# Two heads of a pair as two half-height matmuls, with one maximum for both

**Profile.** How to read it: one execution, slowest core, us unless ns; L and a number is a source line. 1 busy time by engine, 2 the same in 40 slices (tenths; PEclk the granted TensorE clock), 3 DMA queues, 4 the chain that set the end, 5 groups by cost and what they waited for, 6 DMA issues and landing times.

```text
span 915.0 us, 15748 instructions
## 1 busy us (share of the span) xinstructions
PE 824.5 (90%) x4909; PEld 538.3 (59%) x4909; DVE 648.0 (71%) x1378; ACT 471.6 (52%) x781; POOL 543.4 (59%) x617
## 2 busy tenths in 40 slices
PE   4896997998898899998999979899989999899996
PEld 3685763554454445454544535355568887788885
DVE  6785995898887787898877938855544566565646
ACT  3452324665555555565556655566753443466641
POOL 7994432397867875789787796855050534243434
PEclk9999998999999999999999989899999999999998
DMA  6469579434237882343963112131479901233318
GB/s 224 148 185 252 198 133 145 116 88 130 75 116 143 170 205 84 100 138 94 206 138 122 70 36 76 53 100 53 157 237 225 251 14 64 85 109 103 101 44 267
DMA packets 98604, 120.25 MB, mean 131 GB/s; under 512 B 15607, under 2 KB 79162, under 8 KB 97338
## 3 DMA queue, kind: packets, MB, share of 16 engines
q1 hardware_dynamic: 95118, 110.84, 45.2%
q0 software_dynamic: 3408, 8.43, 2.7%
HBM read 57.66 MB, written 61.71 MB: 130 GB/s over the span
## 4 chain that ended last, share of the span: by engine, by line
PE 38%; issue 24%; POOL 21%; DMA 6%; DVE 6%; ACT 2%; SPq 2%; POOLq 0%; DVEq 0%; ACTq 0%
POOL qkp L991 6%; PE mx L1842 4%; PE o L1953 4%; PE st L1937 4%; POOL avp L1028 3%; POOL avp L1010 2%; DMA ain<-sa 2%; PE pg L2044 2%; DMA sa<-qksb 2%; PE pu L2033 1%; POOL mraw L1049 1%; PE pg L2045 1%; PE pg L2046 1%; ACT pt L1253 1%; POOL aout L1028 1%
## 5 line engine op out<-in xcount | busy, mean ns | idle before, releaser
L1253 ACT ACTIVATE pt<-st 128x1024 f32<-128x1024 f32 (+3 forms) x320 | 274.5, 894 | 166.7 <-PE st L1937 91.5
L1457 DVE TENSOR_REDUCE mxp<-mx 128x1 f32<-128x512 f32 (+1 forms) x468 | 288.1, 662 | 83.3 <-PE mx L1842 62.9
L1842 PE MATMUL mx<-ks,qs 128*128 128x512 f32 (+3 forms) x640 | 228.9, 411 | 9.0 <-DVE mxp L1457 6.2
L1937 PE MATMUL st<-qs,ks 128*128 128x512 f32 (+3 forms) x640 | 196.6, 392 | 27.8 <-ACT pt L1253 21.8
L1842 PEld LDWEIGHTS mx<-ks,qs 128*128 128x128 f32 x640 | 114.4, 192 | 140.3 <-DVE mxp L1457 82.0
L1953 PE MATMUL o<-pt,v 128*17 128x512 f32 (+3 forms) x1280 | 154.7, 557 | 0.0
L1937 PEld LDWEIGHTS st<-qs,ks 128*128 128x128 f32 x640 | 113.6, 195 | 63.4 <-ACT pt L1253 42.0
L1010 POOL TENSOR_TENSOR avp<-aexp,ain 128x256 f32<-128x256 f32 (+1 forms) x64 | 79.9, 1281 | 73.0 <-ACT aexp L1284 73.0
L991 POOL TENSOR_TENSOR qkp<-ain 128x256 f32<-128x256 f32 (+1 forms) x64 | 97.3, 1554 | 18.9 <-DMA ain<-sa 18.9
L1028 POOL TENSOR_TENSOR avp<-avp 128x128 f32<-128x128 f32 (+2 forms) x144 | 92.9, 675 | 0.0
L1116 POOL DMA_INDIRECT yrows<-xin,rows x39 | 38.2, 981 | 70.2 <-ACT xin L1336 70.2
(11 more groups left out here) (252 smaller groups left out, 1589.1 us busy)
## 6 DMA issues: line engine op xcount, KB each, us to landing
hrows<-pad SPq DMA_DIRECT2D x17, 1032.0 KB, 8.9
mraw<-wmoe SPq DMA_DIRECT2D x17, 384.0 KB, 4.2
wsp<-mhi SPq DMA_DIRECT2D x17, 384.0 KB, 6.7
wsp<-mraw SPq DMA_DIRECT2D x17, 384.0 KB, 6.5
ain<-sa SPq DMA_DIRECT2D x16, 384.0 KB, 3.1
rows<-hrows SPq DMA_DIRECT2D x39, 129.0 KB, 2.1
qs<-sq SPq DMA_DIRECT2D x18, 256.0 KB
ks<-sq SPq DMA_DIRECT2D x18, 256.0 KB
```

Of the source, the lines that this page charges most:

```text
L1253: act.activation(pt[:, s % 2, pr, :, off:CH], st[pr][:, :, off:CH], ACT.Exp).then_inc(exped, 1)
L1457: dve.tensor_reduce(mxp[:, u % 2, r, pairs[0]:pairs[-1] + 1, e, k0 // CH], bank[:, 0:w * len(pairs)].rearrange("p (s k) -> p s k", k=w), A ...
L1842: last = pe.matmul(bank[:, n * w:(n + 1) * w], qs[g % 2][:, pair, e, q0:q0 + P], ks[g % 2][:, pair, k0:k0 + w], start=n == 0, stop=not dia ...
L1937: last = pe.matmul(st[pr][:, e, off:CH], ks[g % 2][:, pr, kb * P:(kb + 1) * P], qs[g % 2][:, pr, e, c * CH + off:(c + 1) * CH], start=True ...
```

**Timings so far.**

- median of 3 runs: 911.85 us (909.61 to 921.23)
- profiled execution: 916.83 us, span 915.0 us
- TensorE matmul busy: 824.5 us (90%)
- VectorE busy: 648.0 us (71%)
- ScalarE busy: 471.6 us (52%)
- GpSimd busy: 543.4 us (59%)
- granted TensorE clock, mean: 0.964

**Task.**

```
xn = layernorm(x)                                  # x: 2048 tokens x 256
x + mix_over_heads(xn) + block(xn)
# mix_over_heads: per token a causal 16 x 16 softmax over the heads
# block: causal self-attention over the 2048 tokens, then a mixture of experts
def block(x):
    q, k, v = rope(rms(x) @ wq + bq), ...          # 16 heads of 16
    scores = einsum('bqhd,bkhd->bhqk', q, k) / 4   # causal mask
    ctx = softmax(scores) @ v
    x = x + ctx @ wo
    h = rms(x); top 2 of 8 experts + shared expert
    return x + (routed + shared)
```

**Change tried.** The heads of a pair go into row halves: one in rows 0 to 49, the other in rows 64 to 113, of one query stack without copies and zeros. A score matmul or piece then reads only its half of the rows (50 or 48), and those of the two heads follow each other into different banks. A maximum piece now covers both heads in a pair of banks with a single VectorE reduction of up to 1,024 numbers. There are two such pairs (four banks) in place of three single ones, and a transpose that shares them takes up a whole pair. Scores have three single banks in place of two pairs, and an exponential reads one head (512 numbers) where it read two (1,024). The VectorE instruction that added the mask while it took the maximum is gone; the mask comes from TensorE in all diagonal pieces. The clearing of the query stacks is gone too, and the second stack is loaded earlier.

```diff
-                for pairs in ([[0, 1]] if 2 * w <= CH else [[0], [1]]):
-                    for e in range(2):
-                        out.append((u, r, pairs, e, b * CH, w, diagonal))
+                    out.append((u, r, pairs, b * CH, w, diagonal))
...
-        mx = [ps(f"mx{i}", [P, CH], F32, p2) for i in range(3)]
-        st = [ps(f"st{i}", [P, 2, CH], F32, p2) for i in range(2)]
+        mxw = [ps(f"mx{i}", [P, 2, CH], F32, p2) for i in range(2)]
+        mx = [w[:, 0, :] for w in mxw]
+        st = [ps(f"st{i}", [P, CH], F32, p2) for i in range(3)]
...
-            pool.memset(qs[0][:, :, :, :].bitcast(F32), 0.0).then_inc(q_zero[0], 1)
...
-                act.wait_ge(st_ready, 2 * s + pr + 1)
-                act.activation(pt[:, s % 2, pr, :, off:CH], st[pr][:, :, off:CH], ACT.Exp).then_inc(exped, 1)
+                for e in range(2):
+                    n = 4 * s + 2 * pr + e
+                    act.wait_ge(st_ready, n + 1)
+                    act.activation(pt[:, s % 2, pr, e, off:CH], st[n % 3][:, off:CH], ACT.Exp).then_inc(exped, 1)
...
-                if i >= AHEAD and diagonal and len(pairs) == 1:
-                    dve.tensor_tensor_reduce(bank[:, 0:w], bank[:, 0:w], mmaxw[:, CH - w:CH], 1.0, 3.0 * NEG, ALU.add, ALU.max,
-                                             mxp[:, u % 2, r, pairs[0]:pairs[0] + 1, e, k0 // CH]).then_inc(mx_read, 1)
-                else:
-                    dve.tensor_reduce(mxp[:, u % 2, r, pairs[0]:pairs[-1] + 1, e, k0 // CH],
-                                      bank[:, 0:w * len(pairs)].rearrange("p (s k) -> p s k", k=w), AX.X, ALU.max).then_inc(mx_read, 1)
+                dst = mxp[:, u % 2, r, pairs[0]:pairs[-1] + 1, :, k0 // CH].rearrange("p s e -> p e s")
+                dve.tensor_reduce(dst, mxw[BANK_AT["piece", i] % 2][:, :, 0:w * len(pairs)].rearrange("p e (s k) -> p e s k", k=w),
+                                  AX.X, ALU.max).then_inc(mx_read, 1)
...
-                    last = pe.matmul(bank[:, n * w:(n + 1) * w], qs[g % 2][:, pair, e, q0:q0 + P],
-                                     ks[g % 2][:, pair, k0:k0 + w], start=n == 0, stop=not diagonal and n == len(pairs) - 1)
+                    for e in range(2):
+                        half = slice(HALF * e, HALF * e + KROWS)
+                        last = pe.matmul(banks[:, e, n * w:(n + 1) * w], qs[g % 2][half, pair, q0:q0 + P],
+                                         ks[g % 2][half, pair, k0:k0 + w], start=n == 0, stop=not diagonal and n == len(pairs) - 1)
...
-                bank = mx[at % 3]
-                if at >= 3:
+                bank = mx[at % 2]
+                if at >= 2:
...
                 for e in range(2):
-                    last = pe.matmul(st[pr][:, e, off:CH], ks[g % 2][:, pr, kb * P:(kb + 1) * P],
-                                     qs[g % 2][:, pr, e, c * CH + off:(c + 1) * CH], start=True, stop=not diagonal)
+                    n = 4 * s + 2 * pr + e
+                    if n >= 3:
+                        pe.wait_ge(exped, n - 2)
+                    half = slice(HALF * e, HALF * e + KROWS + 2)
+                    last = pe.matmul(st[n % 3][:, off:CH], ks[g % 2][half, pr, kb * P:(kb + 1) * P],
+                                     qs[g % 2][half, pr, c * CH + off:(c + 1) * CH], start=True, stop=not diagonal)
```

More of the change, by code:

```diff
@@ L53 @@
 KROWS = 3 * HD
+HALF = P // 2
 F32 = mybir.dt.float32
@@ L111, in pieces_by_gap @@
 def pieces_by_gap():
-    cost = [p[5] * len(p[2]) + 100 for p in PIECES]
+    cost = [2 * p[4] * len(p[2]) + 200 for p in PIECES]
     share = [0.36, 0.28, 0.36]
@@ L230 @@
 FIRST_TILES = FIRST_COLS // P
-CLEAR_FROM = 4
+STACK_FROM = 10
 def block_program(nc, x, wproj, bqkv, wln, wo, wr, wmoe, consts, sel, out, sq, sa, sx, sn, sc, sz):
@@ L266, in block_program @@
         mhi = sb("mhi", [P, 2, 6, P], F32R, s2)
-        qs = [sb("qs0", [P, 2, 2, T], F32R, s2)]
+        qs = [sb("qs0", [P, 2, T], F32R, s2)]
+        sb("hold0", [P, 2, T], F32, s2)
         ks = [sb("ks0", [P, 2, T], F32R, s2)]
@@ L280, in block_program @@
         s12 = s2.enter_context(ExitStack())
-        qs.append(sb("qs1", [P, 2, 2, T], F32R, s12))
+        qs.append(sb("qs1", [P, 2, T], F32R, s12))
+        sb("hold1", [P, 2, T], F32, s12)
         ks.append(sb("ks1", [P, 2, T], F32R, s12))
@@ L298, in block_program @@
         ctxs = sb("ctxs", [P, 2, CH // P, G * HD], F32, s12)
-        mmaxw = sb("mmaxw", [P, CH], F32, s12)
         s12.close()
@@ L418, in block_program @@
         tp = [ps(f"tp{i}", [P, CH], F32, p1) for i in range(2)]
-        pqk = [ps("pqk0", [P, CH], F32, p1)]
+        pqk, pka = [ps("pqk0", [P, CH], F32, p1)], [ps("pka0", [P, CH], F32, p1)]
         qt = [ps(f"qt{i}", [P, 4, P], F32, p1) for i in range(2)]
         pqk.append(ps("pqk1", [P, CH], F32, p1))
-        pka = [ps(f"pka{i}", [P, CH], F32, p1) for i in range(2)]
-        pva = [pqk[1], pka[0]]
+        pka.append(ps("pka1", [P, CH], F32, p1))
+        pva = [pqk[1], pka[1]]
         p1.close()
         p2 = ExitStack()
-        mx = [ps(f"mx{i}", [P, CH], F32, p2) for i in range(3)]
-        st = [ps(f"st{i}", [P, 2, CH], F32, p2) for i in range(2)]
+        mxw = [ps(f"mx{i}", [P, 2, CH], F32, p2) for i in range(2)]
+        mx = [w[:, 0, :] for w in mxw]
+        st = [ps(f"st{i}", [P, CH], F32, p2) for i in range(3)]
         o = ps("o", [P, CH], F32, p2)
@@ L477, in block_program @@
         v_ones = sem("v_ones")
-        q_zero = [sem(f"q_zero{i}") for i in range(2)]
         k_ones = sem("k_ones")
@@ L482, in block_program @@
         zb_set = sem("zb_set")
-        sz_out = sem("sz_out")
         mx_ready = sem("mx_ready")
@@ L628, in side_bank @@
             if (w, c) in EARLY_BANKED:
-                return mx[BANK_AT["side", EARLY_BANKED.index((w, c))] % 3]
+                return mx[BANK_AT["side", EARLY_BANKED.index((w, c))] % 2]
             return side[side_use[w, c] % 2]
@@ L689, in stack_part @@
             def stack_part(g, n, cols, landed):
[L691 to L695, removed]
                 b, e = n // 2 % 3, n % 2
-                rows = slice(KROWS * e + HD * b, KROWS * e + HD * b + HD)
+                rows = slice(HALF * e + HD * b, HALF * e + HD * b + HD)
                 if n < STACK_PARTS // 2:
-                    piece, base, into = (0, 0, 1)[b], 0, qs[g % 2][rows, :, e, cols]
+                    piece, base, into = (0, 0, 1)[b], 0, qs[g % 2][rows, :, cols]
                 else:
@@ L716, in neg_out @@
                         rows2 = nmr[4 * e + 2 * n:4 * e + 2 * n + 2, u % 2, :]
-                        sp.dma_start(qs[g % 2][2 * KROWS:2 * KROWS + 2, n, e, c * CH:(c + 1) * CH].bitcast(F32), rows2).then_inc(nr_in[u % 4], 16)
-            sp.wait_ge(zb_set, 1)
-            sp.dma_start(sz.rearrange("a b c (x n) -> (a b c x) n", n=CH // 2), zb[0:8 * T * 2 // CH, :].bitcast(F32)).then_inc(sz_out, 16)
+                        sp.dma_start(qs[g % 2][HALF * e + KROWS:HALF * e + KROWS + 2, n, c * CH:(c + 1) * CH].bitcast(F32), rows2).then_inc(nr_in[u % 4], 16)
             for t in range(NT):
@@ L728, in _ @@
                     sp.wait_ge(k_ones, 1)
-                    sp.wait_ge(q_zero[0], 1)
                 if FIRST_TILES + 2 <= t < FIRST_TILES + 5:
@@ L744, in _ @@
                     t = n // 2
-                    if t == 0:
-                        for par in range(2):
-                            sp.wait_ge(sa_out[par], 16 * (NT // 2))
                     aq_out(t)
@@ L755, in _ @@
                         load_stack(0, slice(FIRST_COLS + CH, T), stk_in[0])
-                    if t == CLEAR_FROM + 8:
-                        sp.wait_ge(q_zero[1], 1)
-                    if CLEAR_FROM + 8 <= t < CLEAR_FROM + 11:
+                    if t == STACK_FROM:
+                        sp.wait_ge(sx_out, 16 * NCH)
+                    if STACK_FROM <= t < STACK_FROM + 3:
                         for part in range(2):
-                            stack_part(1, 2 * (t - CLEAR_FROM - 8) + part, slice(0, T), stk_in[1])
+                            stack_part(1, 2 * (t - STACK_FROM) + part, slice(0, T), stk_in[1])
             for par in range(2):
@@ L775, in _ @@
             next_a = 2
-            sp.dma_start(ks[1][2 * KROWS:P, :, :].bitcast(F32), ks[0][2 * KROWS:P, :, :].bitcast(F32)).then_inc(stk_in[1], 16)
+            for e in range(2):
+                ones2 = slice(HALF * e + KROWS, HALF * e + KROWS + 2)
+                sp.dma_start(ks[1][ones2, :, :].bitcast(F32), ks[0][ones2, :, :].bitcast(F32)).then_inc(stk_in[1], 16)
             for part in range(STACK_PARTS // 2, STACK_PARTS):
@@ L816, in _ @@
                         sp.wait_ge(av_done, UNIT_LAST[(g - 1) * NCH - 1] + 1)
-                    if 0 <= at <= STACK_PARTS:
+                    if 0 <= at < STACK_PARTS:
                         stack_part(g, at, slice(0, T), stk_in[g % 2])
@@ L949, in _ @@
                     factors(2, slice(8, NT), NCH)
[L951 to L963, removed]
```

(66 more changed lines are left out.)

**Forecast.** TensorE was taken to bound the attention steps, with GpSimd the floor after the change. Saving 50 to 65 us there and 12 to 20 elsewhere, about 72 us in sum, gave 840 us, range 802 to 878.

**Outcome.** The kernel now needs 13.4% more time.

The kernel takes 1041.1 us (median of four runs, 1029.64 to 1046.48) where the kernel before took 914.04 in its four: ratio 1.134, 95% interval 1.1204 to 1.1476. The forecast was 840 us.

What follows compares the result with a forecast made beforehand.

Steps and rivals of the forecast that it cites:

- The step that failed: Attention steps, 150 to 600 us: half-height pieces and scores take about 140 us less of TensorE, some 15 coming back.
- That halves run side by side: Attention steps: the two heads' matmuls overlap in row halves, assumed from the weighted sum's small tiles without a row showing it.
- The way named for a bad end: Halves do not overlap: TensorE's work stays, and masks, waits and smaller exponentials bring 930 us.
- what the prediction feared of three score banks: Scores: with three banks the second head waits for an exponential and loses its overlap; no size given.
- The waits for banks: Maxima and scores: two bank pairs, half blocked by a transpose, and three score banks bring waits; no size given.
- ScalarE's smaller reads: Exponentials: two of 598 ns for one of 1,022, about 34 us more on ScalarE, leaving it near 65%.
- VectorE's saving: Maxima: one reduction for two saves 26 us over 160 pairs, and the masked maxima some 15 more.
- GpSimd as the floor: Attention steps: GpSimd gains nothing and, at about 83% of the stretch, becomes the floor.
- Its wait for the exponential: GpSimd's 62.8 us of waiting for the head mixing's exponential shrinks as the steps shorten.

**Why the prediction was wrong.**

- **Main cause: with the half-height matmuls TensorE stays at its lower clock for much of the time.** With the row halves alone, in the banks and order of before, the kernel took 991.84 us where the kernel before took 912.86, and the mean granted clock was 0.819 to 0.845 instead of 0.964. With half-height matmuls that could not overlap, as both heads used the first head's rows, it took 1309.41 us at a mean of 0.641, and between 300 and 500 us TensorE was busy for every microsecond at 1.2 GHz; the kernel before, with as many matmuls at full height one after the other, has 0.964. So it is these matmuls and not their overlap; why they leave the clock low stays open, since 288 extra matmuls of 64 rows of zeros raised it. If the clock has two levels, the mean says how long it was low: 2 x (1 - 0.820) x 1027.8 = 370 us after, 2 x (1 - 0.964) x 915.0 = 66 us before.
- **The step that failed** was that scores and pieces would hold TensorE for half as long, 140 us less from 150 to 600 us, so that it would need "roughly 290 of those 450 us" and no longer bind. Over the whole kernel the two hold it for 422.6 us where they held it for 425.5, and in those 450 us it is busy for 421.49 where it was busy for 414.97. The step halved durations that had been measured at a clock of about 0.97, and took for granted that this clock would stay. It did not: the weighted sum, which nothing touched, went from 625 to 771 ns for a matmul. And a half was too much even at the upper level: a score and a piece of 512 columns hold TensorE there for 0.33 and 0.27 us on average (430 to 470 us) where it was 0.34 and 0.41 (150 to 600 us), a fifth less. That would be about 55 of the 140 us, an estimate from these rows. TensorE stayed the bound where the clock was low.
- **That halves run side by side** was taken on trust and holds for the pieces: two of 512 columns ended in 0.50 us at the upper clock, where one alone had taken 0.47 and two in a row 0.72. The Trainium skill, "TensorE: Matmul & The Clock Gate", section "Part 3: Packing small matmuls — row/col tiling", says that small matmuls placed in different row groups run concurrently; this trace agrees, with that 0.50 us. The way named for a bad end, no overlap at all and 930 us, was thus not what happened. What happened is what the prediction feared of three score banks: in 107 of 320 pairs of scores the second head's matmul starts only when the first has ended, and the scores hold TensorE for 243.0 us where they held it for 196.6 (the lower clock has its part in that).
- **The waits for banks** were named as a risk and given no term. With the new banks, reductions, exponentials and masks alone, and full-height stacks, the kernel took 954.5 us against 912.86: 42 us, and TensorE's two waits for a score bank grew from 32.4 and 15.6 to 83.3 and 31.2 us (150 to 600 us). This is the second cause, and the two ratios multiply to the whole: 1.0834 x 1.0472 = 1.1345 for a measured 1.134.
- **ScalarE's smaller reads** were put at 34 us of busy time on that engine. They add some (494.7 us busy after, 471.6 before), and it costs nothing: with four single score banks and one exponential for each head the kernel before took 913.7 us against 918.24, ratio 0.9967. Off the path, busy time had no price.
- **VectorE's saving** of 26 us and some 15 for the masked maxima was too large, and beside the point: over the whole kernel reductions and masked maxima went from 288.1 + 65.7 to 330.1 us, 24 less, and the reductions then waited 149.9 us for pieces (62.9 before).
- **GpSimd as the floor** was not reached. Its wait for the exponential, which was to shrink with shorter steps, grew from 62.8 us (150 to 600 us) to 102.6 (150 to 700 us), 15 times each, as the steps became longer.
- **What a step costs at either level.** Of the weighted sum's matmuls (eight to a step) the changed kernel did 144 from 290 to 370 us, at 0.50: 18 steps, 4.4 us each. From 430 to 470 us, at 1.00, it did 96: 12 steps, 3.3 us each. The kernel before did 96 in those 40 us as well. So where the clock was full, TensorE's shorter matmuls bought no time either: its matmuls waited for ScalarE for 3.0 us ahead of the scores of 512 columns, and its weight loads for those scores for 8.8 us. The steps of such stretches are not the same ones, so this is a rough comparison. Over 370 us at the low level it makes about 370 x (4.4 - 3.3) / 4.4 = 92 us, an estimate, beside the 79 us that the row halves alone cost.

**What to carry to other kernels.**

Before halving a matmul's time because two fit side by side, ask what the granted clock will do: a row of the same kernel at the same clock is only a price if the engine goes on doing the same kind of work. Give a matmul that no one touched a look in the trace after; if it has become slower, the clock has moved, and busy shares no longer compare. Two matmuls in a row may already overlap in part: take the length of such a pair from the trace (here 0.72 us, against 0.50 side by side), and not twice that of one. And buffers dealt out anew are a cost of their own, which one run with that part of the change alone can price.

**What the runs showed of the hardware that was not expected.**

- TensorE can be busy without a gap and stay at 1.2 GHz: 100.00 of 100 us at a clock of 0.50, twice in a row, in the kernel whose scores and pieces are matmuls of 50 and 48 rows that use the same rows and so cannot overlap. The Trainium skill, "TensorE: Matmul & The Clock Gate", section "What's actually happening", says that the default is the throttled state and that activity releases it. Here the records show TensorE busy throughout for 200 us, and the clock does not rise; the measurement decides.
- Adding matmuls that compute nothing made a kernel faster: 288 matmuls of 64 rows of zeros took the changed kernel from 1041.1 to 1014.53 us (ratios to the kernel before 1.134 and 1.1132, whose intervals just stand apart) and the mean clock from 0.802 to 0.820 in its runs to 0.855 to 0.877. The same number at 128 rows brought the clock to 0.891 to 0.907 and no time (1045.68 us). Why the lower ones raised the clock at all, when the scores and pieces of 50 and 48 rows leave it low, stays open.
